# Fused cross, self and cross attention with MLP: stacks of 72 and 75 rows in place of 96 and 128, the first item prepared apart, zero matmuls in the start, a new order

## What was changed

Stacks of 72 rows are multiplied for the scores; three rows behind them (72 to 74) hold the maxima, and in the key stacks ones, which five DMAs write from a tile of ones. The fills are gone. The loads of the start lie on two queues, SyncE's and ScalarE's, and ScalarE issues six of the first item's nine query copies. For the first item VectorE alone makes the parts, from tiles of their own for keys and queries, keys first. TensorE multiplies zeros 5 times before its first load is waited for and 26 times behind the first query projection. TAKES is another weave of the same steps.

```diff
+FIRST_Q_BY = {"act": ((0,), (1,)), "sp": ((), (2,))}
 BLOCKS = PARTS * PARTS
 STACK = BLOCKS * HD
-M_ROW = 96
-M_STEP = 8
+M_ROW = STACK
+WITH_M = M_ROW + PARTS
...
+W_FIRST, W_NEXT = W_K0 + 1, W_V0 + 1
+WARM_EARLY, WARM_LATE = 5, 26
...
+    if n == 0:
+        return [("kc0", 0, 0), ("q0", 0, 0), ("kc_parts", 0, 0), ("kc_parts", 0, 1), ("q_parts", 0, 0), ("q_parts", 0, 1),
+                ("masks", 0, 0)]
...
 TAKES = (
-    "ppppppppMMpMMMppppMpMMMpMMMMMvvMMMpMApAMAAAMpMAMpMAAMMApAMAAMAMMMAMpAMMAAMMcpAccMAApcAcApAAMcMApMcAA"
...
+    "pppppppppMMMMvMppMMpMMMMpMpMMvMMMpAMAMpMpAAApMAAMMAAMpMAAMMAAMAApMppAMMAMcpMpMAcAcMMcAAAcAAcMApMAAcA"
...
+        def stack_parts(queue, dst, parts, of_query, split_to, count, done, which=range(PARTS)):
+
+            for part in which:
+                queue.wait_ge(split_to, (count - 1) * SPLIT + PART_AT[part])
+                for other in range(PARTS):
+                    c = part * PARTS + other if of_query else other * PARTS + part
+                    queue.dma_start(dst[c:STACK:BLOCKS], parts[:, part, :]).then_inc(done, 16)
...
             sp.dma_start(w[:, 0:W_FIRST], weights[:, 0:W_FIRST]).then_inc(first_in, 16)
-            sp.dma_start(vec[:], vectors).then_inc(first_in, 16)
+            sp.dma_start(ctx_tr[0][:], ctx_t[0]).then_inc(ctx_in[0], 16)
+            sp.dma_start(vec[:], vectors).then_inc(vec_in, 16)
             sp.dma_start(mask_i, mask.rearrange("(t p) k -> p t k", p=P)).then_inc(masks_in, 16)
             sp.dma_start(mask_ti, mask_t).then_inc(masks_in, 16)
-            sp.dma_start(row[:], rows.partition_broadcast(P)).then_inc(rows_in, 16)
+            sp.dma_start(w[:, W_FIRST:W_NEXT], weights[:, W_FIRST:W_NEXT]).then_inc(first_in, 16)
+            for later in (1, 2):
+                sp.dma_start(ctx_tr[later][:], ctx_t[later]).then_inc(ctx_in[later], 16)
+
+            sp.wait_ge(ones_set, 1)
+            for ring in kc_st:
+                sp.dma_start(ring[M_ROW:WITH_M], ones_rows[:, 0:SK]).then_inc(kc_ones, 16)
...
+                if kind == "q_parts" and n == 0:
+                    stack_parts(sp, q_st[0], q16[0], True, q_split, 1, q_stacked[0], FIRST_Q_BY["sp"][k])
...
+                        for ring in k_st:
+                            sp.dma_start(ring[M_ROW:WITH_M], ones_rows[:]).then_inc(k_ones, 16)
...
-            act.wait_ge(fill_set, 2)
-            to_fill = [(q, 0) for q in q_flat] + [(k, 1) for k in k_flat]
-
-            def fill_next():
-
-                stacked, value = to_fill.pop(0)
-                target = rest_words(stacked)
-                act.activation(target, fill[REST_ROW:P, value:value + 1].broadcast_to(list(target.shape)), ACT.Copy)\
-                    .then_inc(qk_set, 1)
-
-            later_fills = {("kc_parts", 0): 1, ("q_parts", 1): 3}
-            fill_next()
-            act.wait_ge(first_in, 32)
+            act.dma_start(x_tr[0][:], x_t[0]).then_inc(x_t_in[0], 16)
+            act.dma_start(row[:], rows.partition_broadcast(P)).then_inc(rows_in, 16)
+            for later in (1, 2):
+                act.dma_start(x_tr[later][:], x_t[later]).then_inc(x_t_in[later], 16)
+            act.wait_ge(vec_in, 16)
...
+                if kind == "q_parts" and n == 0:
+
+                    stack_parts(act, q_st[0], q16[0], True, q_split, 1, q_stacked[0], FIRST_Q_BY["act"][k])
+                elif kind.endswith("_parts") and n:
...
-                        for _ in range(later_fills.get((kind, n), 0)):
-                            fill_next()
...
-            dve.memset(fill[:, 0:1], 0.0).then_inc(fill_set, 1)
-            dve.memset(fill[:, 1:2], ONES_PAIR).then_inc(fill_set, 1)
-            for stacked in kc_flat:
-                dve.memset(rest_words(stacked), ONES_PAIR).then_inc(kc_set, 1)
+            for ring in m_all:
+                dve.memset(ring[:], 0.0).then_inc(m_set, 1)
+            dve.memset(ones_rows[:], 1.0).then_inc(ones_set, 1)
...
+                if kind == "kc0" and n == 0:
+                    for to, done in ((kc16[:, 0], kc_split), (first_kc, v_out)):
+                        dve.tensor_scalar(to, src[:, 0:SK], column(V_BK0), SCALE, ALU.add, ALU.mult).then_inc(done, 1)
+                if kind == "kc_parts" and (n, k) == (0, 0):
+                    dve.wait_ge(v_out, V_AT[PLACE[("kc0", 0, 0)]] + 1)
+                    dve.wait_ge(kc_split, 1)
+                    for to in (first_rest, kc16[:, 1]):
+                        dve.tensor_tensor(to, first_kc, kc16[:, 0], ALU.subtract).then_inc(kc_split, 1)
+                if kind == "kc_parts" and (n, k) == (0, 1):
+                    dve.wait_ge(kc_split, 3)
+                    dve.tensor_tensor(kc16[:, 2], first_rest, kc16[:, 1], ALU.subtract).then_inc(kc_split, 1)
+                if kind == "q_parts" and (n, k) == (0, 0):
+                    dve.wait_ge(e_done, E_AT[PLACE[("q0", 0, 0)]] + 1)
+                    dve.tensor_copy(q16[0][:, 0], val[:]).then_inc(q_split, 1)
+                    dve.wait_ge(q_split, 1)
+                    dve.tensor_tensor(rot[:, 0], val[:], q16[0][:, 0], ALU.subtract).then_inc(q_split, 1)
+                    dve.wait_ge(q_split, 2)
+                    dve.tensor_copy(q16[0][:, 1], rot[:, 0]).then_inc(q_split, 1)
+                if kind == "q_parts" and (n, k) == (0, 1):
+                    dve.wait_ge(q_split, 3)
+                    dve.tensor_tensor(q16[0][:, 2], rot[:, 0], q16[0][:, 1], ALU.subtract).then_inc(q_split, 1)
+                if kind == "kc0" and n:
...
+            def keep_warm(count):
+
+                for _ in range(count):
+                    pe.matmul(ps_o[:], m_all[0][:, 0, :], m_all[0][:].rearrange("p t c -> p (t c)"), start=True, stop=True)
+
+            pe.wait_ge(m_set, 1)
+            keep_warm(WARM_EARLY)
+            pe.wait_ge(first_in, 16)
...
                     pe.matmul(e_unit()[:, 0], w[:, W_Q0], x_tr[b][:], start=True, stop=True).then_inc(e_full, 1)
+                    if n == 0:
+                        keep_warm(WARM_LATE)
...
+                            rhs = k_st[n % RING][0:STACK, h + m, 0:keys]
...
+                        if n == 0:
+                            pe.wait_ge(kc_ones, 16 * Q_RING)
+                        if n == SELF * B:
+                            pe.wait_ge(k_ones, 16 * RING)
...
-                            ins = pe.matmul(dst, k_st[n % RING][:, h, kt * P:(kt + 1) * P], queries[:, h, kt * P:S],
-                                            start=True, stop=not by_pe)
+                            ins = pe.matmul(dst, k_st[n % RING][0:WITH_M, h, kt * P:(kt + 1) * P],
+                                            queries[0:WITH_M, h, kt * P:S], start=True, stop=not by_pe)
```

More of the change, by code:

```diff
@@ L58 @@
 NEVER = -3.0e38
-ONES_PAIR = float(np.array([0x3F803F80], np.uint32).view(np.float32)[0])
 SCALE = float(np.float32(1.0) / np.sqrt(np.float32(HD)))
 (W_Q0, W_K0, W_V0, W_O0, W_Q1, W_K1, W_V1, W_O1, W_Q2, W_K2, W_V2, W_O2) = range(12)
-W_FIRST = W_V0 + 1
+W_FIRST, W_NEXT = W_K0 + 1, W_V0 + 1
+WARM_EARLY, WARM_LATE = 5, 26
 W_FC1, W_FC2, N_W = 12, 12 + NF, 12 + 2 * NF
@@ L127, in prepare @@
         out += [("kc0" if plain else "kc", n, 0), ("kc_parts", n, 0), ("kc_parts", n, 1)]
-    return out + ([("masks", 0, 0)] if n == 0 else [])
+    return out
 def after(n):
@@ L184 @@
 TAKES = (
-    "ppppppppMMpMMMppppMpMMMpMMMMMvvMMMpMApAMAAAMpMAMpMAAMMApAMAAMAMMMAMpAMMAAMMcpAccMAApcAcApAAMcMApMcAA"
[L186 to L192, removed]
+    "pppppppppMMMMvMppMMpMMMMpMpMMvMMMpAMAMpMpAAApMAAMMAAMpMAAMMAAMAApMppAMMAMcpMpMAcAcMMcAAAcAAcMApMAAcA"
+    "AMAAMcMAMpMcAcpvAcpMMAMAcpAMAcAMpAMcApAAMAMcAAMAMMckMAMMMMcMMMpMMMAMMcMMpAMpMMAMMMMMMMMMpMvMMMMcAMMM"
+    "AApMMMAMMMAMAMpMMAMMckcAcAMAAvAAAMAMAMAAAcMAAAcMMMApMMcMMAAMMMAcMMAMpAMAApAMAMAcAMMApMAMMMAMAMMMAvMA"
+    "AAMAMAAAcAAMMcpAAAAMMAAAcMAMAAAAMAMAMAcMMMApvkcAMpccAAMMpAMMAMAAMAMAAAAAMAMAMAMApMAAAAcAMMApMAMMMAMA"
+    "MMAMMMAAAMMAMAAAcAMMMAAAMAMAMAMAMAMAAAAAMAMpAMAMMMMpMkMAcAMpcAAMMAMMAMMAMMAAMAMAAMMpAAMAMAMMpAMAMAMM"
+    "AAAMMMAAAMAMMAAAMMcMpAAMMAAMAAcpMAMAAMAAAMMpMAAMAMAAAcMMMAAMMAcAAAMpAMMcMAvMApAcAAAAcAAAApAAMMAAAAAA"
+    "AAApcAAvMAAAcAAAAAAMpAApAAAAAAMMMAMAAAAAAMMAAApAMMAMAMMMAMAApcMMApAcAAMpcAMpMAApAAcAMvcAMpvcMMMAAcMA"
+    "MpAAAcpMMMAAMMMcAMpAMAAApcAMpAfAfAMcMMMAAMcAMAcAMMAAMMMAcAMAAMAcAAMfAAfAcvAAAAAAcAcAAAAAcAAccccfcfcf"
     "f"
@@ L300, in build @@
         gel = [[rot[:, 0], rot[:, 1], o_un[r][:, 0], o_un[r][:, 1]] for r in range(RING)]
+        first_kc, first_rest = (rot[:, 1, i * SK:(i + 1) * SK] for i in range(2))
         e = sb("e", [P, 2, GROUP, S])
@@ L304, in build @@
         started = sb("started", [P, 2])
[L305 to L310, removed]
+        ones_rows = sb("ones_rows", [PARTS * H, S], BF16)
+        first_in, vec_in, tab_in, masks_in, rows_in, rest_in = (sem(f"{n}_in") for n in ("first", "vec", "tab", "masks", "rows", "rest"))
+        x_t_in, ctx_in, x_in = sems(B, "x_t_in"), sems(B, "ctx_in"), sems(B, "x_in")
```

(76 more changed lines are left out.)

## What the kernel has to compute

```python
def _L0_xattn_ref(q, k, v, mask, ...):            # k = v = context
    scores = einsum('bhqd,bhkd->bhqk', qh, kh) / sqrt(8)
    scores = where(mask == 0, -1e9, scores)
    e = exp(scores - max(scores)) * mask
    probs = e / (sum(e) + 1e-9)
    x = (probs @ vh) @ Wo.T + bo + q
    return layer_norm(x) * ln_g + ln_b

def _forward(x, y, ...):                          # y = context
    h = _ln(x, ln1);  q, k = rope(h @ sa_wq * scale), rope(h @ sa_wk)
    x = x + _attn(q, k, h @ sa_wv, causal=True) @ sa_wo + sa_bo
    h = _ln(x, ln2);  q, k = rope(h @ ca_wq * scale), rope(y @ ca_wk)
    x = x + _attn(q, k, y @ ca_wv, causal=False) @ ca_wo + ca_bo
    h = _ln(x, ln3)
    return x + (gelu(h @ fc1_w + fc1_b) @ fc2_w + fc2_b)
```

## The kernel as it stood

| | |
|---|---|
| time, median of 3 | 414.77 us (413.45 to 415.81) |
| profiled execution: its own time / span | 416.96 us / 415.2 us |
| PE busy | 355.9 us, 86% of the span, 2800 matmuls |
| ACT busy | 270.1 us, 65% |
| DVE busy | 264.6 us, 64% |
| POOL busy | 167.1 us, 40% |
| chain that ended last, by engine | PE 58%, ACT 14%, DVE 14%, issue 5%, DMA 4% |
| mean granted TensorE clock | 0.958 |

### Profiler output for the unedited kernel

One profiled execution on the slowest core, in us unless ns is written; L12 is line 12 of the kernel. 1 busy time (PEld: TensorE's weight loads), 2 busy tenths in 40 slices (PEclk: granted clock), 3 DMA queues, 4 the chain that ended last, 5 costly groups with the idle time before them and its releaser, 6 DMA issues.

```text
span 415.2 us, 7643 instructions
## 1 busy us (share of the span) xinstructions
PE 355.9 (86%) x2800; PEld 188.7 (45%) x2800; DVE 264.6 (64%) x669; ACT 270.1 (65%) x379; POOL 167.1 (40%) x255
## 2 busy tenths in 40 slices
PE   4073999888798989997999799989798899999786
PEld 1042555444353634454445445544335456654454
DVE  3146467799899988873997278946336582822430
ACT  6792656585375368664776867668767896787242
POOL 6205012202237276744657565647655270200220
PEclk9995999999899999996999999999899999999689
DMA  6464723024013302111300321112103022000001
GB/s 199 124 174 115 291 60 96 18 77 142 17 38 93 99 7 75 40 58 62 115 3 0 96 89 52 19 59 64 21 2 121 16 89 51 27 5 26 2 1 50
DMA packets 36736, 27.94 MB, mean 67 GB/s; under 512 B 12495, under 2 KB 35727, under 8 KB 36444
## 3 DMA queue, kind: packets, MB, share of 16 engines
q1 hardware_dynamic: 36700, 27.47, 22.3%
HBM read 5.53 MB, written 1.05 MB: 16 GB/s over the span
## 4 chain that ended last, share of the span: by engine, by line
PE 58%; ACT 14%; DVE 14%; issue 5%; DMA 4%; POOL 3%; SPq 1%; ACTq 0%; DVEq 0%; POOLq 0%
PE ps_o L851 13%; PE ps_v L797 10%; PE ps_e L823 8%; DVE negm L682 5%; ACT e L584 4%; PE ps_v L884 4%; ACT rot L549 3%; PE ps_e L832 3%; PE ps_v L803 3%; PE ps_v L865 3%; PE ps_e L876 3%; PE ps_e L759 3%; DVE hat L644 2%; PE ps_e L829 2%; PE ps_e L830 2%
## 5 line engine op out<-in xcount | busy, mean ns | idle before, releaser
L584 ACT ACTIVATE e<-ps_e 77x1024 f32<-77x1024 f32 (+2 forms) x192 | 147.6, 807 | 69.3 <-PE ps_e L823 40.4
L682 DVE TENSOR_REDUCE negm<-ps_v 128x6 f32<-128x462 f32 (+5 forms) x272 | 154.4, 615 | 58.4 <-PE ps_v L797 39.2
L851 PE MATMUL ps_o<-e,v_st 77*32 77x512 f32 (+4 forms) x768 | 81.8, 502 | 2.9 <-DVE res L709 1.2
L509 POOL TENSOR_SCALAR_AFFINE_SELECT e<-e 128x256 f32<-128x256 f32 x128 | 51.2, 410 | 41.6 <-ACT e L584 39.7
L797 PE MATMUL ps_v<-k_flat,q_flat 96*128 96x512 bf16 (+3 forms) x256 | 61.5, 307 | 3.0 <-DVE negm L682 0.9
L823 PE MATMUL ps_e<-q_flat,k_flat 128*128 128x512 bf16 (+3 forms) x256 | 53.7, 308 | 4.4 <-DMA q_flat<-m_tr 2.2
L487 POOL TENSOR_TENSOR rstd<-var,minus_half 128x4 f32<-128x4 f32 x16 | 16.7, 1041 | 76.4 <-DVE var L638 76.1
L354 POOL TENSOR_TENSOR rot<-rot,tab 128x512 f32<-128x512 f32 (+1 forms) x28 | 27.6, 1008 | 45.0 <-ACT rot L549 45.0
L803 PE MATMUL ps_v<-causal,ident 128*128 128x128 bf16 (+2 forms) x176 | 43.5, 247 | 0.0
L797 PEld LDWEIGHTS ps_v<-k_flat,q_flat 96*128 96x128 bf16 x256 | 22.5, 99 | 31.5 <-DVE negm L682 17.9
L797 PEld LDWEIGHTS ps_v<-kc_flat,q_flat 96*128 96x128 bf16 x512 | 29.6, 102 | 15.1 <-issue 4.9
(11 more groups left out here) (105 smaller groups left out, 483.4 us busy)
## 6 DMA issues: line engine op xcount, KB each, us to landing
q_flat<-q SPq DMA_DIRECT2D x108, 128.0 KB
k_flat<-k SPq DMA_DIRECT2D x36, 128.0 KB
kc_flat<-kc SPq DMA_DIRECT2D x72, 19.2 KB
w<-in_weights SPq DMA_DIRECT2D x1, 1088.0 KB, 5.3
h_tr<-in_x_t SPq DMA_DIRECT2D x4, 256.0 KB, 3.2
resb<-in_x SPq DMA_DIRECT2D x4, 256.0 KB, 5.0
tab<-in_rope SPq DMA_DIRECT2D x1, 1024.0 KB, 7.7
out<-res SPq DMA_DIRECT2D x4, 256.0 KB, 2.3
```

The costliest lines, as they stand in the source:

```text
L509: pool.affine_select(out=both, in_=both, pattern=[[0, 2], [1, P]], compare_op=ALU.is_ge, fill=0.0, base=0, channel_multiplier=-1).then_inc ...
L584: act.activation(e[0:keys, place % 2, 2 * u:2 * u + 2, 0:cols], ps_e[0:keys, E_AT[at] % E_RING, :, 0:cols], ACT.Exp).then_inc(e_done, 1)
L682: dve.tensor_reduce(negm[n % RING][:, t, h:h + heads], src[:, 0:heads * keys].rearrange("p (h k) -> p h k", h=heads), AX_X, ALU.max, negat ...
L851: ins = pe.matmul(ps_o[32 * j:32 * j + 32, S - cols:S], v_st[n % RING][0:keys, at_v:at_v + 32], e[0:keys, place % 2, j, 0:cols], start=fir ...
```

## On the chip

Change in run time: +4.6%.

The changed kernel took 437.23 us (median of 4; 432.69 to 444.96) against 414.95 us for the kernel before in the same session: ratio 1.0456, 95% interval 1.0405 to 1.0507. It is slower by 4.6%; faster was forecast.

The account below looks back on a forecast made before the run. From the first exp at 41.97 us on, TensorE was taken to bound the kernel, so savings at the start shift the rest: 414.8 - 7.3 (start) - 0.5 (order) = 407.0 us, 8 in 10 between 401.5 and 412.

Parts of the forecast that it names:

- a start 7.3 us shorter: Start of the kernel: first item's maxima leave SyncE near 31.8 us, not 39.09 us, shifting all that follows; 7.3 us gained.
- a gain of 0.5 us from the order: New weave of steps in TAKES: worth plus or minus 3 us, entered as 0.5 us of gain.
- that copy's place in the issuing queue: Copy of item 0's maxima on SyncE: issued near 31.8 us instead of 39.09 us, behind the other issues.
- the fewer rows: Matmuls over fewer rows: claimed to change no count of columns; no gain or loss entered.
- The first score: Start on TensorE: twelve copies of 0.69 us from about 7 us, then landing; scores near 17.5 us, 4.5 us earlier.
- The 2 us to land: First item's stacking copies at the start: estimated time to land before the scores can begin, 2 us.
- The step about the fills: ScalarE's fills before the first maxima: 3.61 and 4.06 us, 7.67 us together, leave the chain, but not all is won.
- the 24 issues: SyncE before the first maxima: item one's copies, keys, residual loads and rows of ones, 0.69 us each, behind the first twelve.
- The zero matmuls: TensorE's early gap, 12.27 us before: 26 matmuls take 5.7 us, or 11.4 us at half clock, and still nearly fit.
- The strongest story for the slower side: TensorE's steady part: two more low-clock stretches of 3.6 us and 2 us of gaps, ending at 416 us; slower: chance 0.05.

## Review

### Why the prediction was wrong

It said 407.0 us, range 401.5 to 412, by a start 7.3 us shorter and a gain of 0.5 us from the order. The changed kernel took 437.2 us, 22 us more than before.

**The main cause was no term of the sum.** The copy of the row maxima into the query stack used to go to rows 96, 104 and 112 and now goes to 72, 73 and 74. The prediction counted that copy's place in the issuing queue and took its landing as unchanged, saying of the fewer rows only that they change no count of columns. From issue to the matmul that it releases the copy, alone in flight, took 2.74 us before and 3.67 us after. With the new start and order kept and fills in place of the DMAs of ones, the kernel took 437.2 us with the maxima at rows 72, 73 and 74, and 420.2 us with them at rows 72, 80 and 88, where the copy took 2.72 us: 17.0 of some 23 us. With 128 rows multiplied, spacing the three rows was worth 13.1 us by the medians (415.7 against 428.8 us) and some 10 us by the ratios to the kernel before (1.0069 against 1.0313), and placing them side by side in the kernel before cost 4.6 us (418.3 against 413.8 us; ratio 1.0172, interval 1.0096 to 1.0247). The traces show that the packets run for the same time in both layouts (1.4 to 2.4 us behind the issue) and that the completion comes about 1 us later. The Trainium skill, in "SBUF — State Buffer", section "Door 1: The DMA port swizzle", puts partitions 72 to 74, and likewise 96 to 98, on one port for DMA, while 96, 104 and 112 reach three different ones, as do 72, 80 and 88.
**Why 1 us became 17.** The copy is made once for each of the twelve items, and TensorE waited for it ten times, 16.4 us in all, against three times and 2.2 us before. Each wait leaves TensorE idle, and the granted clock falls to half (1.2 GHz) behind the long ones. Two profiles with few rows, 75 with the maxima side by side and 89 with them eight apart, take this apart: the span of 432.3 us against 415.8 us, 16.5 us more, holds 17.9 us of waits for the copy against 11.9 us, and 375.7 us of busy TensorE against 365.7 us at mean clocks of 0.929 and 0.955. That is 6.0 us of waiting and 10.0 us of the same matmuls running slower. With 128 rows multiplied the two profiles divide otherwise: of 10.5 us more (428.4 against 417.9 us), waits for the copy make up 10.7 us and busy TensorE 1.7 us, at mean clocks of 0.936 and 0.939. So that the waits are paid again in the clock is seen with few rows and not with many, in one execution of each kernel. Nor is every wait the rows' doing: among other transfers two of the twelve copies released their matmuls only 4.6 to 5.2 us after their issue in both profiles with few rows, and the longest wait was 4.7 us with spaced rows and 4.2 us with neighbouring ones. The Trainium skill, in "TensorE: Matmul & The Clock Gate", section "HAM oscillation — how this bites in real kernels", describes waits for DMA that each send the following matmuls off at half rate; these traces agree in that the clock fell to half behind such waits; with 75 rows it stood there for 22 us on end behind the wait of 4.2 us, while with 89 rows it averaged 0.89 over the 30 us behind the wait of 4.7 us.

**The order was sized with the wrong sign.** The prediction gave it 0.5 us of gain. The kernel before with the new order alone took 417.8 us against 413.8 us, 4.0 us more (ratio 1.0120, interval 1.0057 to 1.0182). The new order puts the exps of an item closer behind the copy of its maxima: 10.3 us of waits for it in place of 2.2 us even with the fast landing. That fits the neighbouring rows' cost of 4.6 us in the old order and 13 to 17 us, by the medians, in the new one.

**The start gave nothing of its 7.3 us.** The first score was forecast near 17.5 us and came at 22.52 us, against 22.07 us before. Splitting the issues over two queues did not speed up what they feed: the six copies on ScalarE's queue, each 128 KB, were issued by 16.6 us, but the last packets of that queue ended at 21.3 us, with SyncE's queue moving its share and the next item's copies between them. Between 16 and 22.5 us the core moved 165 GB/s; the kernel before moved 166 GB/s from 12 to 16 us, while one queue made the first item's query copies. The 2 us to land that the sum allowed were an estimate; even the copy of the maxima, 48 KB alone in flight, took 2.7 us. Also the first query copy could only be issued at 10.79 us, not at 8.39 us: the projections started at 5.76 us, when the context had landed, ScalarE loaded its table behind them (1.28 us, which lay ahead of the data before), and the keys went first. The step about the fills was right in part: without them the maxima of the first item were ready at 33.83 us and not at 39.06 us. But their copy stood in SyncE's queue behind nine copies of keys, which took 8.65 us there in place of 6.34 us, and was issued at 38.29 us, 0.80 us earlier than before; the slower landing ate that, and the first exp came at 42.26 us against 41.97 us. The sum had the 24 issues ahead of it at 0.69 us each, 16.6 us; they were through 22.6 us after the first twelve. SyncE waited 2.5 us for ScalarE's parts of item one, and two single issues took 2.29 and 3.38 us, in a stretch in which the DMA engines were busy.

**The zero matmuls** were forecast to take 5.7 us inside a pause of TensorE that lasted 12.27 us before. They ran from 8.03 to 15.73 us, 7.7 us, and stood ahead of item one's query projection: it ran at 15.56 us, where the kernel before had it at 7.74 us. ScalarE waited 6.44 us for it, and SyncE the 2.5 us for what ScalarE made of it. They bought nothing visible: behind them TensorE had little to do until 22.52 us, the granted clock fell, and the first scores ran at half of it until 29.0 us. There six score matmuls of 77 columns took 0.59 us in place of 0.39 us; in the kernel before they took 0.59 us only until some 25 us. The changed kernel in those two stretches:

```profile
16.00:22.50 6.50, 0.58 (x2) 0.01 (x1) 0.00 (x0) 1.95 (x3) 2.31 (x2) 0.71 0.54 165
22.50:30.00 7.50, 7.46 (x69) 5.51 (x70) 5.18 (x11) 0.54 (x2) 0.65 (x2) 0.57 0.80 184
```

**The rows multiplied** were expected to change nothing. With the maxima in neighbouring rows, 75 rows took 437.2 us and 128 rows 428.8 us, although no matmul has other columns. The clock was lower with 75 rows (0.900 to 0.929 in four executions against 0.936 to 0.955). With spaced rows the step from 128 to 89 rows, 4.4 us, isn't clear of the spread. The strongest story for the slower side that the prediction told, gaps and a lower clock in the steady part, ending at 416 us, named the right place; it missed what would open the gaps, and its price ended 21 us below the measured time.

What stays open: whether the port or some other property of neighbouring rows delays the completion, and why the kernels with 75 rows and neighbouring maxima ran at the lower clock for longer, which the one with 89 rows did not. The zero matmuls alone weren't taken out, so what the 2.5 us of SyncE's waiting cost in the end is not shown.

### What to carry to other kernels

When a small DMA stands between two engines, count its landing, not its issue, and look at where its bytes go: three rows eight apart took 48 KB in 2.7 us, three neighbours in 3.7 to 3.9 us. Ask how many of its repetitions the order leaves uncovered, since a wait on TensorE can be paid a second time in the clock (6 us of waiting and 10 us of slower matmuls here with few rows; with 128 rows the waits alone made the difference). A schedule that is packed more tightly around a transfer is only as good as the landing time that it was packed for.

### What the runs showed of the hardware

- The completion of a DMA can lag behind its packets by what its destination costs: packets ended 2.4 us after the issue in both layouts, the waiting matmul started at 2.7 or at 3.7 us. A profile's packet times alone would not have shown it.
- Behind a wait of some 4 us the granted clock was at half for 22 us on end with 75 rows multiplied and TensorE busy all the time; with 128 rows it averaged 0.88 in the same stretch, and with 89 rows 0.89 over 30 us behind a wait of 4.7 us.
- A second queue for the same kind of copies gave no more throughput: 165 GB/s with two, 166 GB/s with one in the kernel before.
